# Transposing the first four key tiles on TensorE, two more groups of constant matmuls, and late key tiles one turn later

## The chip, the cores and the metric

One Trainium2 chip, eight NeuronCores, one program on all of them. Each core computes one of the eight batch entries, with no exchange between cores. The metric is device time in microseconds of the slowest core. Cores 0 to 3 are one die, 4 to 7 the other.

## The reference

Per batch entry x is 2048 x 1024 (tokens by features), float32. The weights are int32 (gate and up 3072 x 1024, down 1024 x 3072).

```python
xn = layernorm(x)
logp = log_softmax(xn); p = exp(logp)
kl = sum(p * logp)[:, None] - p @ logp.T      # 2048 x 2048
attn = softmax(-kl)
x = x + attn @ xn + (silu(xn @ wg.T) * (xn @ wu.T)) @ wd.T    # w = int / 127
```

The row term of kl drops out of the softmax. So what the kernel computes for a key tile j and query tiles t is exp(xn_j . p_t + a bias of the key), and the softmax's sum comes from a column of ones beside xn.

## The kernel before

The 2048 tokens are 16 tiles of 128. Everything of the attention stays in SBUF. The work has five stages: a first one that is pipelined over tiles, then attention (L363 to L367), two more groups of scores between the attention groups, and six blocks of gate and up (L390, L404) and down projections (L440), which are dense on TensorE.

The first stage runs in turns k = 0 to 17 (`for k in range(NT + 2)` on TensorE; each engine has its own loop over the same turns). For tile k:

- SP (SyncE) loads x (L253, half tiles for tiles 0 and 1 at L243 and, from ScalarE's queue, L514). A load of tile t waits until tile t - 3 has landed.
- VectorE takes the statistics (L557, L561, L564), ScalarE the reciprocal deviation (`rstd`, L480, L483), VectorE the product of mean and deviation (L569).
- GpSimd writes xn in bf16 (L287), and ScalarE exp of xn in float32 with its sum (`exp_tile`, L491).
- VectorE divides by the sum (`p_tok`, L576 and L583), which gives p in bf16, in one of two buffers.
- xn and p are needed transposed, features on the partitions. For xn a DMA transpose in the crossbar does it, issued by SP (L268), for all 16 tiles. For p tiles 0 to 7 (`EARLY = 8`) TensorE does it against an identity (`transp_p`, eight matmuls at L326 into PSUM bank 4 or 5), and VectorE copies the result to SBUF (`evac_pT`, L590). P tiles 8 to 15 go through the crossbar (L262).

The order on VectorE within turn k is: p of tile k - 1, mean times deviation of tile k, statistics of tile k + 1, the copy of the transposed p tile k - 1. On ScalarE: `rstd(k)`, half of the score evacuations of turn k - 1, `exp_tile(k)`, a logarithm (`neg_lse`), the other half. On TensorE: half of the score units of turn k, `transp_p(k - 1)`, the other half of the units, constant matmuls.

A score unit (`score`, L341) takes one key tile j and two or four query tiles ("quarters"): eight matmuls of 256 or 512 columns. `score_units` plans which units stand in which turn, at most ten quarters in each, and only for key tiles under a limit, `keys`: k - 1 up to turn 6, k - 2 behind it. A unit's first matmul waits for its key tile's transposed xn (`s_xnTd[j]`) and for its p tiles. Turn 3 has units (0, 0, 2) and (1, 0, 2) (key tile, first query tile, quarters), turn 4 (2, 0, 2), turn 5 four units with ten quarters, beginning with (0, 2, 2), the first that needs p tiles 2 and 3.

Constant matmuls (`warm`, L317) multiply zeros into an unused PSUM bank; nothing reads them. There are 24 in front of turn 0 (`WARM = {-1: 24, ...}`), eight at the end of turn 1 and eight at the end of turn 2. The identity is the second DMA in front of turn 0 on SP behind x tile 2 (L256), and TensorE waits for it once, behind the first 24.

Of the kernel before, what the change touches and what calls it, by code (L numbers as in the profile page):

```python
# [30 lines left out]
LAST = [(0, 512, 6), (512, 256, 7), (768, 256, 0)]  # L31

EARLY = 8


WARM = {-1: 24, 1: 8, 2: 8}

QUARTERS = 10

# [1 line left out]
def score_units():  # L41

    done, at = set(), {}
    for k in range(NT + 2):
        at[k], quarters = [], 0
        room = QUARTERS if k <= NT else 8 * NT

        keys = NT if k > NT else max(k - 1 if k <= 6 else k - 2, 0)
        for t0 in (0, 4):
            for j in range(keys):
                halves = [(j, t, 2) for t in (t0, t0 + 2)
                          if (j, t) not in done and t + 1 <= k - 2]
                if len(halves) == 2:
                    halves = [(j, t0, 4)]
                for u in halves:
                    if quarters + u[2] <= room:
                        at[k].append(u)  # L60
                        quarters += u[2]
                        done.update((j, t) for t in range(u[1], u[1] + u[2], 2))
    return at
# [28 lines left out]
def build_nc():  # L92
# [15 lines left out]
    with contextlib.ExitStack() as ctx:  # L108
# [58 lines left out]
        s_exp = sem("exp")  # L167
        s_nls = sem("neg_lse")
        s_m1e = sem("score_ev")
        s_silu = sem("silu")  # L170

        s_pTr = sem("p_tr")
        s_m1 = sem("score")
        s_att = sem("att")
        s_m3 = sem("gateup")
# [53 lines left out]
        def tr_p_bank(t):  # L229
            return (4 + t % 2) * 1024  # L230

        def dc_view(ap, t):
            return ap.rearrange("p (dc t) -> p dc t", dc=NDC)[
                :, :, t * 128:(t + 1) * 128]
# [5 lines left out]
        @block.sync  # L240
        def _(sy):
            for t in range(2):
                sy.dma_start(out=xs(t)[:, 0:512],  # L243
                             in_=x_r[:, t, 0:512]).then_inc(s_xh[t][0], 16)

            def load_x(t):

                if t == 3 or t == 4:
                    sy.wait_ge(s_xh[t - 3][0], 16)
                    sy.wait_ge(s_xh[t - 3][1], 16)  # L250
                elif t > 4:
                    sy.wait_ge(s_x[t - 3], 16)
                sy.dma_start(out=xs(t), in_=x_r[:, t, :]).then_inc(s_x[t], 16)  # L253

            load_x(2)
            sy.dma_start(out=sb_id[:, :], in_=id_hbm[:, :]).then_inc(s_id, 16)  # L256
            for t in range(3, 5):
                load_x(t)
            for k in range(NT + 1):
                if k > EARLY:  # L260
                    sy.wait_ge(s_pc, k)
                    sy.dma_start(  # L262
                        out=dc_view(pT_gu[:, :], k - 1),
                        in_=p_sl(k - 1, 0, D),
                        transpose=True).then_inc(s_pTd[k - 1], 16)
                if k < NT:
                    sy.wait_ge(s_xnc, k + 1)
                    sy.dma_start(  # L268
                        out=dc_view(xnT[:, :], k), in_=xtok_sl(k, 0, D),
                        transpose=True).then_inc(s_xnTd[k], 16)  # L270
                if k + 5 < NT:
                    load_x(k + 5)
            for tt in range(NT - 1):
                sy.wait_ge(s_acc, (NBLK - 1) * NT + tt + 1)
                sy.dma_start(out=o_r[:, tt, :], in_=xs(tt)).then_inc(s_out, 16)
            for i in (0, 2):
                c0, n, _bk = LAST[i]
                sy.wait_ge(s_acc, NBLK * NT + i)
                sy.dma_start(out=o_r[:, NT - 1, c0:c0 + n],
                             in_=xs(NT - 1)[:, c0:c0 + n]).then_inc(s_out, 16)  # L280
            sy.wait_ge(s_out, (NT - 1 + len(LAST)) * 16)
# [31 lines left out]
        def _(te):  # L313
# [6 lines left out]
            def transp_p(t):  # L320
# [6 lines left out]
                                       p_sl(t, dc * 128, 128), sb_id[:, :])  # L327
                ins.then_inc(s_pTr, 1)

            def score(n):  # L330
                j, t0, nt = UNITS[n]
                te.wait_ge(s_xnTd[j], 16)
                for t in new_tiles(n):
                    if t < EARLY:
                        te.wait_ge(s_pTe, t + 1)
# [11 lines left out]
            def attend(ii):  # L347
# [6 lines left out]
                if ii == 0:  # L354

                    te.wait_ge(s_pTe, EARLY)
                if ii == 1:

                    te.wait_ge(s_m1e, NEARLY)
# [91 lines left out]
            for k in range(NT + 2):  # L451
                units = len(UNITS_AT[k])
                before = units // 2
                for _u in range(before):
                    score(n)
                    n += 1
                if 1 <= k <= EARLY:
                    transp_p(k - 1)
                for _u in range(units - before):
                    score(n)  # L460
                    n += 1
                warm(WARM.get(k, 0))
# [14 lines left out]
        def _(a):  # L477
# [8 lines left out]
            def exp_tile(t):  # L486
                a.wait_ge(s_nmr, t + 1)
                if t >= 2:
# [4 lines left out]
                             scale=st_rstd[:, t:t + 1],  # L493
                             accum_out=st_s[:, t:t + 1]).then_inc(s_exp, 1)

            def neg_lse(t):
                a.wait_ge(s_rs, t + 1)
                a.activation(st_nls[:, t:t + 1], st_rs[:, t:t + 1],
# [22 lines left out]
            for k in range(NT + 3):  # L521
                late = len(UNITS_AT.get(k - 1, ()))
                if k < NT:
                    rstd(k)
                for _u in range((late + 1) // 2):
                    evac_score(n)
                    n += 1
# [159 lines left out]
```

## Time and profile before

| | us |
| --- | --- |
| median of 3 runs | 750.52 (749.75 to 752.16) |
| the profiled execution | 750.76 |
| its spans, cores 0 to 3 | 748.3, 749.1, 747.5, 746.6 |
| its spans, cores 4 to 7 | 748.2, 746.1, 747.7, 746.3 |
| TensorE busy on core 1 | 738.6, 99% of the span |
| VectorE, ScalarE, GpSimd busy | 244.1, 124.8, 29.0 |

The profile is of the slowest core, core 1, where no other is named. A span runs from the first to the last instruction of a core; the execution's own time is longer by what lies around it. TensorE's share is so high that only the first slices of the span have idle time. The page says nothing of where the first stage ends, so the timeline has to be read for it, on several cores.

In a timeline row the columns are: start in us, busy time in us, engine, line, operation, result and operands by the program's names, the shape, the number of instructions merged into the row, and in brackets the idle time of the engine before it with what ended it. The busy time of a row of matmuls includes the latency of the last one, so that the next row can start a little before its end. A queue such as SPq issues a DMA; its transfer lands later.

### The profile page before, as it was taken

The page shows a single profiled execution, that of the slowest core. Times are in us where ns is not written, and L with a number is a line of the kernel's source. Part 1 is how long each engine was busy: PE and PEld are TensorE (multiplying, and loading weights), DVE is VectorE, ACT ScalarE, POOL GpSimd, SP SyncE. Part 2 cuts the span into 40 slices and gives each one's busy share as a digit, 9 for nine tenths or more (in the row PEclk, how much of TensorE's full clock was granted, in tenths as well). Part 3 has the DMA queues.
Part 4 walks back from the last instruction along what each step waited for, and adds up shares of the span by engine and source line. Part 5 has one row for each costly group of instructions (what it writes and reads, how often), then busy time and mean ns, then how long its engine had stood idle before and what let it go on. Part 6 is the DMA issues. An engine that isn't in the chain of part 4 may idle for free.

```text
span 749.1 us, 9346 instructions; the slowest of 8 cores (746.1 to 749.1 us)
## 1 busy us (share of the span) xinstructions
PE 738.6 (99%) x3764; PEld 366.3 (49%) x3764; DVE 244.1 (33%) x301; ACT 124.8 (17%) x204; POOL 29.0 (4%) x38
## 2 busy tenths in 40 slices
PE   8999999999999999999999999999999999999997
PEld 3654664664666444444444444444444444444443
DVE  6753020020122111551137211641147111731156
ACT  5776104104100111001110111001110111001100
POOL 2321000000000100000000000000000000000000
PEclk9999999999999999999999999999999999999999
DMA  9997000000600670621024300730043300000037
GB/s 239 245 178 129 1 0 1 1 1 0 97 18 1 95 130 1 107 35 28 1 43 70 58 1 0 113 55 3 0 66 48 56 1 1 0 1 1 1 153 296
DMA packets 33306, 42.58 MB, mean 57 GB/s; under 512 B 26352, under 2 KB 26608, under 8 KB 30960
## 3 DMA queue, kind: packets, MB, share of 16 engines
q0 software_dynamic: 2592, 18.88, 15.9%
q1 hardware_dynamic: 30240, 22.45, 12.5%
q8 instruction: 31, 0.51, 0.3%
q10 hardware_dynamic: 432, 0.66, 0.2%
q14 instruction: 11, 0.09, 0.1%
HBM read 46.17 MB, written 8.39 MB: 73 GB/s over the span
## 4 chain that ended last, share of the span: by engine, by line
PE 94%; DMA 3%; SPq 1%; issue 1%; DVE 1%; POOL 0%; DVEq 0%; POOLq 0%
PE ps L390 22%; PE ps L404 22%; PE ps L440 22%; PE ps L341 12%; PE ps L367 5%; PE ps L363 5%; PE ps L365 5%; DMA xnT<-xntok 2%; SPq L268 1%; DMA x_sb<-x 1%; SPq L262 0%; POOL xntok L287 0%; PE ps L326 0%; PE ps L430 0%; DVE st_bn L561 0%
## 5 line engine op out<-in xcount | busy, mean ns | idle before, releaser
L404 PE MATMUL ps<-xnT,pT_gu 128*128 128x512 bf16 x768 | 173.6, 379 | 0.0
L390 PE MATMUL ps<-xnT,pT_gu 128*128 128x512 bf16 x768 | 173.6, 379 | 0.0
L440 PE MATMUL ps<-ex_hd 128*128 128x512 bf16 x760 | 165.0, 379 | 0.0
L640 DVE TENSOR_TENSOR ex_hd<-scr,ps 128x1024 bf16<-128x1024 f32 x48 | 58.6, 1221 | 279.9 <-ACT scr L542 279.9
L646 DVE SCALAR_TENSOR_TENSOR x_sb<-ps,x_sb 128x1024 f32<-128x1024 f32 x95 | 115.7, 1224 | 41.4 <-PE ps L440 41.4
L404 PEld LDWEIGHTS ps<-xnT,pT_gu 128*128 128x128 bf16 x768 | 75.1, 98 | 90.6
L390 PEld LDWEIGHTS ps<-xnT,pT_gu 128*128 128x128 bf16 x768 | 75.2, 98 | 90.5
L440 PEld LDWEIGHTS ps<-ex_hd 128*128 128x128 bf16 x760 | 74.4, 98 | 89.7
L542 ACT ACTIVATE scr<-ps 128x1024 f32<-128x1024 f32 x48 | 49.2, 1024 | 413.4 <-PE ps L404 413.4
L341 PE MATMUL ps<-pT_gu,xnT 128*128 128x512 bf16 (+1 forms) x584 | 114.0, 357 | 1.9 <-DMA xnT<-xntok 1.9
L341 PEld LDWEIGHTS ps<-pT_gu,xnT 128*128 128x128 bf16 x584 | 57.5, 99 | 55.9 <-issue 2.8
L367 PE MATMUL ps<-xntok,ex_hd 128*128 128x341 bf16 x256 | 78.9, 308 | 0.0
L363 PE MATMUL ps<-xntok,ex_hd 128*128 128x342 bf16 x256 | 78.9, 308 | 0.0
L365 PE MATMUL ps<-xntok,ex_hd 128*128 128x342 bf16 x256 | 78.9, 308 | 0.0
L509 ACT ACTIVATE ex_hd<-ps,st_nls 128x512 bf16<-128x512 f32 (+1 forms) x73 | 45.2, 632 | 98.9 <-PE ps L341 98.7
L597 DVE RECIPROCAL recd<-ps 128x1 f32<-128x1 f32 x16 | 2.7, 168 | 156.7 <-PE ps L367 156.7
L365 PEld LDWEIGHTS ps<-xntok,ex_hd 128*128 128x128 bf16 x256 | 24.9, 97 | 12.9
L363 PEld LDWEIGHTS ps<-xntok,ex_hd 128*128 128x128 bf16 x256 | 24.9, 97 | 12.9
L367 PEld LDWEIGHTS ps<-xntok,ex_hd 128*128 128x128 bf16 x256 | 24.9, 97 | 12.7
L491 ACT ACTIVATE scr<-x_sb,st_nmr,st_rstd 128x1024 f32<-128x1024 f32 x16 | 19.8, 1239 | 11.9 <-DVE st_nmr L569 11.9
L287 POOL TENSOR_SCALAR xntok<-x_sb,st_rstd,st_nmr 128x1024 bf16<-128x1024 f32 x16 | 19.1, 1195 | 44.5 <-DVE st_nmr L569 44.5
L299 POOL DMA_DIRECT2D pT_gu<-wg x6 | 3.3, 557 | 344.8 <-PE ps L404 217.3
(32 smaller groups left out, 125.4 us busy)
## 6 DMA issues: line engine op xcount, KB each, us to landing
o<-x_sb SPq DMA_DIRECT2D x15, 512.0 KB, 2.8
x_sb<-x SPq DMA_DIRECT2D x14, 512.0 KB, 5.9
pT_gu<-wg POOLq DMA_DIRECT2D x6, 1024.0 KB, 10.2
pT_gu<-wu POOLq DMA_DIRECT2D x6, 1024.0 KB, 16.4
ex_hd<-wd POOLq DMA_DIRECT2D x6, 1024.0 KB, 10.1
x_sb<-x ACTq DMA_DIRECT2D x2, 256.0 KB, 4.6
x_sb<-x SPq DMA_DIRECT2D x2, 256.0 KB, 4.5
xnT<-xntok SPq DMA_TRANSPOSE x16, 4.7
```

The costliest lines, as they stand in the source:

```text
L341: ins = te.matmul(bank(SCORE_BANK[n], nt * 128), xnT_sl(dc, j * 128, 128), pT_sl(dc, t0 * 128, nt * 128), start=(dc == 0), stop=(dc == NDC ...
L363: te.matmul(bank(bk, C3), lhsT, xtok_sl(j, 0, C3), start=st_, stop=sp_)
L365: te.matmul(bank(bk + 1, C3), lhsT, xtok_sl(j, C3, C3), start=st_, stop=sp_)
L367: ins = te.matmul(bank(bk + 2, C3 - 1), lhsT, xtok_sl(j, 2 * C3, C3 - 1), start=st_, stop=sp_)
L390: te.matmul(gate[:, q * 512:(q + 1) * 512], wg_sl(b, dc, hcb), xnT_sl(dc, th * 1024 + q * 512, 512), start=(dc == 0), stop=(dc == NDC - 1))
L404: ins = te.matmul(up[:, q * 512:(q + 1) * 512], wu_sl(b, dc, hcb), xnT_sl(dc, th * 1024 + q * 512, 512), start=(dc == 0), stop=(dc == NDC ...
L440: ins = te.matmul(out[:, q * 512:(q + 1) * 512], hact_sl(hcb, tt * 128, 128), wd_sl(b, hcb, q * 512, 512), start=(hcb == 0), stop=(hcb == ...
L491: a.activation(e32_sl(t), xs(t), AF.Exp, bias=st_nmr[:, t:t + 1], scale=st_rstd[:, t:t + 1], accum_out=st_s[:, t:t + 1]).then_inc(s_exp, 1)
L509: a.activation(ex_sl(sg, j, t0 % 4 * 128, nt * 128), bank(SCORE_BANK[n], nt * 128), AF.Exp, bias=st_nls[:, j:j + 1]).then_inc(s_m1e, 1)
L542: a.activation(e32_sl(idx), unit2((2 * idx) % 4), AF.Silu, scale=S127).then_inc(s_silu, 1)
L640: v.tensor_tensor(out=hact_sl(hcb, th * 1024, 1024), in0=e32_sl(idx), in1=unit2((2 * idx + 1) % 4), op=ALU.mult).then_inc(s_hact, 1)
L646: v.scalar_tensor_tensor(out=xs(tt), in0=unit2(tt % 4), scalar=S127SQ, in1=xs(tt), op0=ALU.mult, op1=ALU.add).then_inc(s_acc, 1)
```

## The change

TensorE transposes xn of tiles 0 to 3 as well (`XEARLY = 4`): a new `transp_xn(k)` in turns 0 to 3 stands behind `transp_p(k - 1)` and ahead of the second half of the units, waits for GpSimd's xn of tile k, and writes PSUM bank 2 or 3. ScalarE copies the result to SBUF (`evac_xnT(k - 1)`, between `rstd(k)` and the score evacuations of turn k). SP issues crossbar transposes of xn for tiles 4 to 15 only, and waits for xn only for those.

The constant matmuls become 18 in front of turn 0 and 6, 8, 8 and 8 at the ends of turns 0 to 3, 48 in place of 40. The identity is loaded ahead of x tile 2. From turn 12 on (`LATE = 11`) `keys` is k - 3 in place of k - 2. The units of turns 3 to 11 are the same; turn 12 has (7, 4, 4) and (8, 4, 4) instead of (9, 0, 4) and (7, 4, 4), turns 13 to 16 have key tiles 9 to 12, both halves, and turn 17 the rest. The number of units, 41 in this stage, stays.

```diff
-WARM = {-1: 24, 1: 8, 2: 8}
+WARM = {-1: 18, 0: 6, 1: 8, 2: 8, 3: 8}
+LATE = 11
...
-        keys = NT if k > NT else max(k - 1 if k <= 6 else k - 2, 0)
+        keys = NT if k > NT else max(k - 1 - (k > 6) - (k > LATE), 0)
...
+        def tr_xn_bank(t):
+            return (2 + t % 2) * 1024
...
+            sy.dma_start(out=sb_id[:, :], in_=id_hbm[:, :]).then_inc(s_id, 16)
             load_x(2)
-            sy.dma_start(out=sb_id[:, :], in_=id_hbm[:, :]).then_inc(s_id, 16)
...
-                if k < NT:
+                if XEARLY <= k < NT:
                     sy.wait_ge(s_xnc, k + 1)
...
+            def transp_xn(t):
+                te.wait_ge(s_xnc, t + 1)
+                if t >= 2:
+                    te.wait_ge(s_xnTe, t - 1)
+                for dc in range(NDC):
+                    o = tr_xn_bank(t) + dc * 128
+                    ins = te.transpose(ps_bf[:, o:o + 128],
+                                       xtok_sl(t, dc * 128, 128), sb_id[:, :])
+                ins.then_inc(s_xnTr, 1)
...
-                te.wait_ge(s_xnTd[j], 16)
+                if j < XEARLY:
+                    te.wait_ge(s_xnTe, j + 1)
+                else:
+                    te.wait_ge(s_xnTd[j], 16)
...
                 if 1 <= k <= EARLY:
                     transp_p(k - 1)
+                if k < XEARLY:
+                    transp_xn(k)
...
+            def evac_xnT(t):
+                a.wait_ge(s_xnTr, t + 1)
+                a.activation(dc_view(xnT[:, :], t), tr_view(tr_xn_bank(t)),
+                             AF.Copy).then_inc(s_xnTe, 1)
...
                 if k < NT:
                     rstd(k)
+                if 1 <= k <= XEARLY:
+                    evac_xnT(k - 1)
```

## Rows read from the trace of the kernel before

**Rows 1.** Cores view: span of each core, mean granted clock.

```profile
core 0: 748.3 us, clock 0.997
core 1: 749.1 us, clock 0.997
...
core 3: 746.6 us, clock 1.000
...
core 6: 747.7 us, clock 1.000
```

**Rows 2.** Timeline (start, us, engine, line), first attention matmul: core 0, then core 1.

```profile
78.31 0.31 PE L363 MATMUL ps<-xntok,ex_hd 128*128 128x342 bf16 x1
...
79.34 0.31 PE L363 MATMUL ps<-xntok,ex_hd 128*128 128x342 bf16 x1
```

**Rows 3.** Timeline of TensorE, core 3, 13 to 24 us.

```profile
13.78 1.89 PE L317 MATMUL ps<-ex_hd 128*128 128x512 bf16 x8
15.51 1.04 PE L341 MATMUL ps<-pT_gu,xnT 128*128 128x256 bf16 x8
...
19.79 0.61 PE L326 MATMUL ps<-sb_id,ptile 128*128 128x128 bf16 x8 [1.71 <-DVE ptile L583]
20.24 1.04 PE L341 MATMUL ps<-pT_gu,xnT 128*128 128x256 bf16 x8
21.82 1.91 PE L341 MATMUL ps<-pT_gu,xnT 128*128 128x256 bf16 x16 [0.54 <-DVE pT_gu L590]
```

**Rows 4.** Timeline of the other engines, core 3, same stretch.

```profile
13.44 1.19 POOL L287 TENSOR_SCALAR xntok<-x_sb,st_rstd,st_nmr 128x1024 bf16<-128x1024 f32 x1 [1.95 <-DVE st_nmr L569]
...
14.70 1.22 SPq L268 DMA_TRANSPOSE xnT<-xntok  x1
...
16.57 1.24 ACT L491 ACTIVATE scr<-x_sb,st_nmr,st_rstd 128x1024 f32<-128x1024 f32 x1 [1.12 <-DVE st_nmr L569]
...
18.76 0.75 DVE L583 TENSOR_SCALAR ptile<-scr,st_rs 128x1024 bf16<-128x1024 f32 x1 [0.18 <-DVE st_rs L576]
...
21.01 0.67 DVE L590 COPY pT_gu<-ps 128x1024 bf16<-128x1024 bf16 x1
```

**Rows 5.** Timeline of TensorE, core 0, 0 to 26 us.

```profile
1.95 7.44 PE L317 MATMUL ps<-ex_hd 128*128 128x512 bf16 x24 [1.95 <-DVE ex_hd L617]
11.96 0.61 PE L326 MATMUL ps<-sb_id,ptile 128*128 128x128 bf16 x8 [2.57 <-DVE ptile L583]
12.40 2.96 PE L317 MATMUL ps<-ex_hd 128*128 128x512 bf16 x8
...
21.54 0.61 PE L326 MATMUL ps<-sb_id,ptile 128*128 128x128 bf16 x8 [1.20 <-DVE ptile L583]
...
23.56 1.91 PE L341 MATMUL ps<-pT_gu,xnT 128*128 128x256 bf16 x16 [0.32 <-DVE pT_gu L590]
```

**Rows 6.** Timeline of GpSimd and VectorE, core 0.

```profile
9.45 1.19 POOL L287 TENSOR_SCALAR xntok<-x_sb,st_rstd,st_nmr 128x1024 bf16<-128x1024 f32 x1 [8.75 <-DVE st_nmr L569]
...
13.31 0.66 DVE L590 COPY pT_gu<-ps 128x1024 bf16<-128x1024 bf16 x1
...
15.14 1.20 POOL L287 TENSOR_SCALAR xntok<-x_sb,st_rstd,st_nmr 128x1024 bf16<-128x1024 f32 x1 [1.89 <-DVE st_nmr L569]
```

**Rows 7.** Stretches of core 0; PEclk is the granted clock.

```profile
12.00:14.00 2.00, 2.00 (x14) 1.10 (x15) 1.90 (x5) 1.83 (x5) 1.20 (x1) 0.77 0.99 219
14.00:16.00 2.00, 2.00 (x12) 1.12 (x11) 1.89 (x5) 0.95 (x2) 0.86 (x1) 0.50 1.09 304
```

**Rows 8.** Timeline of TensorE, core 1: two late waits for the crossbar.

```profile
20.78 4.45 PE L341 MATMUL ps<-pT_gu,xnT 128*128 128x256 bf16 x24 [0.59 <-DMA xnT<-xntok]
...
58.63 1.67 PE L341 MATMUL ps<-pT_gu,xnT 128*128 128x512 bf16 x7 [1.26 <-DMA xnT<-xntok]
```

**Rows 9.** Groups of the page: ScalarE evacuation of 1024 PSUM columns.

```profile
L542 ACT ACTIVATE scr<-ps 128x1024 f32<-128x1024 f32 x48 | 49.2, 1024 | 413.4 <-PE ps L404 413.4
```

**Rows 10.** DMA issues, median us to landing: the identity.

```profile
sb_id<-ident SPq DMA_DIRECT2D x1, 32.0 KB, 7.5
```

More of the change, by code:

```diff
@@ L33 @@
 EARLY = 8
-WARM = {-1: 24, 1: 8, 2: 8}
+XEARLY = 4
+WARM = {-1: 18, 0: 6, 1: 8, 2: 8, 3: 8}
+LATE = 11
 QUARTERS = 10
@@ L169, in build_nc @@
         s_m1e = sem("score_ev")
+        s_xnTe = sem("xnT_ev")
         s_silu = sem("silu")
         s_pTr = sem("p_tr")
+        s_xnTr = sem("xn_tr")
         s_m1 = sem("score")
@@ L356, in attend @@
                     te.wait_ge(s_pTe, EARLY)
+                    te.wait_ge(s_xnTe, XEARLY)
                 if ii == 1:
```

## The prediction

> **What bounds the kernel now.** Read the cores view first. The time is that of the slowest core, core 1 here, 0.8 us behind core 0 and 2.5 us behind core 3 [rows 1]. Next take the start of the first attention matmul on each core, the end of the early score phase: 78.31 on core 0 and 79.34 on core 1 [rows 2]. Span less this start is 748.3 - 78.3 = 670.0 on core 0 and 749.1 - 79.3 = 669.8 on core 1. So everything behind the score phase is one fixed block of TensorE work, 670 us long, and a core's time is 670 us plus the moment at which its attention starts. The change touches only the first 80 us.
>
> Within them, read TensorE's timeline backwards for its last wait. On core 3 it ends at 21.82, where the first unit of turn 5 waited for VectorE's copy of the fourth transposed p tile [rows 3]. From there to its attention (746.6 - 670.0 = 76.6) there is no gap: a backlog of about 54.7 us. Core 0 has the same last wait, ending at 23.56 [rows 5], and 78.31 - 23.56 = 54.75. I call this moment the bulk start. On both cores it is one expression: attention starts at the bulk start plus 54.7. What TensorE does or leaves undone before the bulk start is free, as long as it hands over its transposes in time. VectorE's loop over tiles sets the bulk start; its copy at 21.01 on core 3 lets the 21.82 unit go [rows 3, 4].
>
> Core 1 is the exception. Its matmuls from 20.78 on ran at the low clock (24 of them in 4.45 us, where 16 of this shape took 1.91 on core 3), and it lost 1.26 us more in front of 58.63, waiting for the crossbar's transpose of key tile 11 [rows 3, 8]. Without these two it would stand with the other early cores, near 746. Behind it stands core 0, whose x arrived later: its first normalised tile starts at 9.45 [rows 6]. Cores 2, 4 and 6 follow core 0's pattern, and 5 and 7 that of core 3. So a change that cures core 1 alone can win 749.1 - 748.3 = 0.8 us and no more; then core 0 is the slowest.
>
> **The change, part by part.**
>
> *Late key tiles one turn later.* In turns 12 to 16 the same eight quarters of work are done, but key tiles 9 to 13 are first needed two units later, and tiles 14 and 15 one unit later. One four-quarter unit takes about 1.7 us (eight matmuls of 512 columns; the 128 quarters of the phase take 55 us), so the margin grows by 3.4 us, over twice the 1.26 us stall [rows 8]. That stall goes; it gives 1.26 us on core 1, nothing on cores without it. Next late there is nothing: the backlog covers it.
>
> *Crossbar transposes of tiles 0 to 3 removed.* The wait of core 1 for tile 2 at 20.78 goes (0.59 us and the cost of the low clock, about 4.45 less 2.7 = 1.8 us) [rows 8]. SP no longer waits for xn in turns 0 to 3, so x tiles 5 to 8 are asked for as soon as tiles 2 to 5 have landed. Those loads are not awaited anywhere in the rows up to 24 us, so earlier is worth nothing; that they crowd out tiles 2 to 4 costs nothing while those have some 2 us in hand.
>
> *Identity in front of x tile 2.* It took 7.5 us to land [rows 10] from its issue at 2.45, so about 10. Now it has only the halves of tiles 0 and 1 ahead of it. Even if it landed at 10 as before it would be in time on core 0, where xn of tile 0 is ready at 9.45 + 1.26 = 10.7 [rows 4, 6]. On the early cores, some 2 us ahead, it could hold the first transposes for 1.5 us at most, from 8.5 to 10, and not at all if it lands with the tiles ahead of it. I take nothing, as what follows on those cores has to wait until 14.7 in any case (below).
>
> *32 transposes and their copies.* Eight transposes take 0.61 us, 0.45 to the next instruction (19.79 to 20.24) [rows 3]. ScalarE's copy is a form that the trace lacks: 1024 columns out of PSUM took it 1.02 us elsewhere [rows 9]; VectorE's copy of the same shape took 0.67 [rows 4]. I take 1.02, as it is the same engine. It stands between the rstd and the exp of a tile, where ScalarE idled 1.12 us in turn 3 [rows 4]. So it is hidden from turn 2 on. For turn 1, where the loop isn't full yet, the bounds are 0 and the whole 1.02; I take 0.1, near the lower one, as the row of turn 3 is the nearest.
>
> *Where TensorE becomes the bound.* This is the term that decides. Behind each transpose of p, TensorE now waits for GpSimd's xn of the next tile, which VectorE releases only after it has finished that p tile. Then come the transposes, and then eight constant matmuls, 1.73 us (13.78 to 15.51) [rows 3], with the next p tile's transpose queued behind them. Work it out for core 3. GpSimd starts xn of tile 2 at 13.44, and the crossbar could start on it at 14.70, 1.26 later [rows 4]. So TensorE does: transposes of xn at 14.70 (0.45), constants (1.73), first score unit (1.04 busy, 0.88 to the next), transposes of p tile 2 (0.45), of xn tile 3 (0.45), second score unit (0.88), constants behind the third tile, new (1.73). Sum 6.57: the transpose of p tile 3 starts at 21.27, not 19.79 [rows 3]. VectorE copies it 0.71 later (0.61 and a signal) at 21.98 instead of 21.01, and the bulk starts 0.81 after that, as in the rows, at 22.79 instead of 21.82. That is 0.97 us later, and 1.0 to 1.1 with ScalarE's 0.1. VectorE does not hide it, since its copy waits in its queue, and with it the next tile.
>
> The same for core 0: 15.14 + 1.26 + 6.57 = 22.97 against 21.54; bulk start 22.97 + 0.71 + 0.81 = 24.49 against 23.56, so 0.93 later [rows 5, 6]. I take 0.95 with some of ScalarE's term.
>
> *The clock on the late cores.* On core 0 the constants end at 1.95 + 7.44 = 9.39, TensorE idles 2.57 us, and then the eight constants take 2.96 us instead of 1.89 [rows 3, 5]: the granted clock was 0.77 in 12 to 14 us, and 0.50 (1.2 GHz) in 14 to 16 [rows 7]. From the first average the low stretch begins at about 13.1 (0.46 of 2 us, times two, before 14); it lasts past 16, and I take 16.5. In the kernel before it costs nothing, as 1.20 us of idle time follows at 21.54 [rows 5]. Afterwards 18 constants end at about 8.1, and xn of tile 0 is ready at 10.71: 2.6 us idle again, 1.25 us sooner. If the low stretch moves with it, to 11.8 to 15.2, the six new constants end at 13.1, not 12.5, the transposes of p tile 0 take 0.9 and end at 14.0, and VectorE copies at 14.25 what it was ready to copy at 13.31 [rows 6]. It is 0.95 us late, and every tile behind it. Lower bound: 0.4 us, if the stretch ends early; upper bound 1.5, if all six constants and the transposes fall in it. I take 0.95.
>
> Beside this stands a rule of the Trainium skill (TensorE: Matmul & The Clock Gate, Part 4: PE-mode transpose): transposes do not count as activity for the clock gate. No row of the kernel before tells whether it holds here. It speaks against a change that fills idle time with transposes: by the rule the sum is nearer to that of rival C below, and if transposes do count it stays that of the forecast.
>
> **Sum.** Core 0: 748.3 + 0.95 + 0.95 = 750.2. Core 3: 746.6 + 1.0 = 747.6. Core 1: 749.1 - 1.26 - 1.8 + 1.0 = 747.0, about the level of core 3. So core 0's kind is slowest. The profiled execution took 750.76 us with a slowest span of 749.1, so 1.66 us lie around the span: 751.9. It stood 0.24 us above the median of 750.52, so I forecast 751.6, a change of +0.15%. A change of under 0.3% (2.25 us) can't be told from none here.
>
> **The rivals.**
> *A. The late cores keep the full clock.* Then core 0 ends at 749.3 and the time is 749.3 + 1.66 - 0.24 = 750.7. For it: core 6, also late, shows a clock of 1.000 over its span [rows 1]. Against it: 2.6 us of idle time remain. 0.22.
> *B. VectorE's loop, not TensorE, still sets the bulk start* (if the new waits have more slack than I find, or x arrives a little sooner behind the reordered queue). Then only core 1 is cured: 748.3 + 1.66 - 0.24 = 749.7. To be faster by over 0.3% the late cores would have to fall below 746.6, which needs x on core 0 some 1.7 us sooner; the first loads are issued as before, so I give that little. 0.12 for B, 0.06 for the faster case.
> *C. Slower: the low clock hits twice.* If the transposes with the short waits around them leave TensorE looking idle, a second low stretch falls on turns 1 and 2, and again the constants hold back a transpose of p. The place is TensorE between 10.7 and 18 us of core 0's kind, the price 1.5 us for the first stretch at its upper bound and 0.95 to 1.5 for the second: 748.3 + 0.95 + 1.5 + 0.95 to 1.5 = 751.7 to 752.25, a time of 753.1 to 753.7. It decides once p tile 1 comes over 2 us late. From the rows alone, which show no core with two low stretches behind each other, 0.15.
> *D. Nothing changes its place at all* (the warm-up was never short, the extra work vanishes in idle time) is B's time again and is counted there.
>
> **How the numbers follow.** Forecast 0.45 (751.6, by itself 751.1 to 752.2), A 0.22, B 0.12, faster 0.06, C 0.15. The range takes the forecast, A, most of B and the start of C: 749.6 to 753.1. Faster by over 0.3%: 0.06. Slower by over 0.3% (above 752.8): C and the tail of the forecast, 0.17. Within: 0.77.
>
> **What would show it.** Right: no wait for the crossbar on any core up to 80 us; on the early cores no idle time of TensorE from about 14.7 to the bulk start, and VectorE's fourth copy waiting for TensorE; the bulk start near 22.8 on core 3 and 24.5 to 25.5 on core 0; attention 54.7 us behind it; a low clock on some late cores between 11 and 16 us. Wrong: TensorE still waits for p tile 3 at turn 4 (B); the bulk start unmoved; a longer backlog; a core with two low stretches (C); or an arrival of x that differs from the rows.

## The result and the profile after

The changed kernel takes 752.37 us (median) against 750.72 for the kernel before, measured side by side: a ratio of 1.0021 (95% interval 1.0015 to 1.0027), 0.2% slower. Each kernel had 22 runs; one of each (835.9 and 903.5 us) had a die slowed as a whole and is left out of the ratio. The profiled execution took 752.72 us. Span and granted clock of four of its cores (the four left out lie between 747.9 and 748.8 us, at 0.999 or 1.000):

```profile
...
core 1: 748.6 us, clock 0.999
...
core 3: 749.1 us, clock 0.999
...
core 5: 751.1 us, clock 0.997
...
core 7: 747.6 us, clock 0.998
```

Against [rows 1] two things have changed. The cores lie closer together, seven within 1.5 us. And one core stands 2 us behind all others, with the lowest clock. This is not peculiar to this execution: one core or a few stand apart in most of them. Over the runs of the kernel after, the median core ends at 748.6 us, where the kernel before has 747.5 to 747.6. The slowest core ends at 750.6 or later in 17 of 21 runs, and in all of these its mean clock is 0.998 or less.

From the page of core 5, the busy time of the engines and the score matmuls with the idle time in front of them, and behind it the row of the score matmuls on the page of before (core 1):

```profile
PE 740.5 (99%) x3804; PEld 369.0 (49%) x3804; DVE 244.6 (33%) x301; ACT 128.4 (17%) x208; POOL 29.0 (4%) x38
...
L363 PE MATMUL ps<-pT_gu,xnT 128*128 128x512 bf16 (+1 forms) x584 | 112.3, 353 | 0.1
```

```profile
L341 PE MATMUL ps<-pT_gu,xnT 128*128 128x512 bf16 (+1 forms) x584 | 114.0, 357 | 1.9 <-DMA xnT<-xntok 1.9
```

TensorE does 1.9 us more than the 738.6 of before, and the idle time in front of the score matmuls has gone from 1.9 us to 0.1: the two waits for the crossbar of [rows 8] are no more, and no other core waits for it. The time went up all the same.

TensorE's timeline of core 3, a late core at the full clock, turns 2 to 4 (compare [rows 3]):

```profile
16.67 0.61 PE L345 MATMUL ps<-sb_id,xntok 128*128 128x128 bf16 x8 [0.42 <-POOL xntok L296]
17.11 1.89 PE L326 MATMUL ps<-ex_hd 128*128 128x512 bf16 x8
18.84 1.04 PE L363 MATMUL ps<-pT_gu,xnT 128*128 128x256 bf16 x8
19.71 0.61 PE L335 MATMUL ps<-sb_id,ptile 128*128 128x128 bf16 x8
20.16 0.61 PE L345 MATMUL ps<-sb_id,xntok 128*128 128x128 bf16 x8
20.60 1.04 PE L363 MATMUL ps<-pT_gu,xnT 128*128 128x256 bf16 x8
21.48 1.89 PE L326 MATMUL ps<-ex_hd 128*128 128x512 bf16 x8
23.20 0.61 PE L335 MATMUL ps<-sb_id,ptile 128*128 128x128 bf16 x8
23.65 3.01 PE L363 MATMUL ps<-pT_gu,xnT 128*128 128x256 bf16 x24
```

Line 326 is now the constants, 335 the transposes of p, 345 those of xn, 363 the scores. There is a wait of 0.42 us for GpSimd's xn in turn 2, and behind it an almost solid block of work up to the bulk. The wait for p tile 3, 1.71 us in [rows 3], is gone. The last row merges three units: 24 matmuls in 3.01 us, where eight take 1.04 and sixteen 1.91, so 24 without a gap would take 2.78. The 0.2 us too many is the wait of the second unit for VectorE's copy. The bulk start is therefore read from that copy, which starts at 23.92 (below), plus the 0.81 us that lie between the two in [rows 3, 4] (21.01 to 21.82): 24.7. VectorE's copies of the transposed p tiles 1, 2 and 3 on the same core show who waits now; behind them stand the first two of these copies in the kernel before, also on core 3:

```profile
16.47 0.67 DVE L622 COPY pT_gu<-ps 128x1024 bf16<-128x1024 bf16 x1
...
20.43 0.69 DVE L622 COPY pT_gu<-ps 128x1024 bf16<-128x1024 bf16 x1 [0.71 <-PE ps L335]
...
23.92 0.69 DVE L622 COPY pT_gu<-ps 128x1024 bf16<-128x1024 bf16 x1 [0.23 <-PE ps L335]
```

```profile
14.69 0.67 DVE L590 COPY pT_gu<-ps 128x1024 bf16<-128x1024 bf16 x1
...
17.85 0.67 DVE L590 COPY pT_gu<-ps 128x1024 bf16<-128x1024 bf16 x1
```

The distance from copy to copy is 3.96 us and then 3.49. In the kernel before the same tiles had 3.16 and 3.16 on core 3 (14.69, 17.85, 21.01), of which [rows 4] shows the last. So VectorE's loop loses 0.80 us at tile 2 and 0.33 at tile 3, both times waiting for TensorE. ScalarE's copy of transposed xn, whose form the trace of before lacked:

```profile
17.37 1.02 ACT L523 ACTIVATE xnT<-ps 128x1024 bf16<-128x1024 bf16 x1
```

It took 1.02 us, as [rows 9] suggested, and the exp behind it starts at 18.35, when VectorE has made its operands ready: hidden.

To compare cores whose x arrives at different times, take the distance from GpSimd's first xn to the first attention matmul. Before, it was 68.7 to 68.9 us on the late cores 0, 2, 4 and 6 (core 0: 78.31 - 9.45, [rows 2, 6]). After, it is 69.8 on cores 1 and 3, which are late and at the full clock, 70.1 on core 6, also late, and 71.15 on core 5. First xn and first attention matmul, core 3 and then core 5:

```profile
9.53 1.19 POOL L296 TENSOR_SCALAR xntok<-x_sb,st_rstd,st_nmr 128x1024 bf16<-128x1024 f32 x1 [8.83 <-DVE st_nmr L601]
...
79.36 0.31 PE L386 MATMUL ps<-xntok,ex_hd 128*128 128x342 bf16 x1
...
10.16 1.19 POOL L296 TENSOR_SCALAR xntok<-x_sb,st_rstd,st_nmr 128x1024 bf16<-128x1024 f32 x1 [9.46 <-DVE st_nmr L601]
...
81.31 0.31 PE L386 MATMUL ps<-xntok,ex_hd 128*128 128x342 bf16 x1
```

That is 1.0 us for late cores, and 1.3 more for the core at the low clock. The early cores 0, 2, 4 and 7 have 70.2 to 71.3, against 68.8 to 69.2 on the early cores 3, 5 and 7 before. They lose more than 1.0, but end at 748.5 or sooner and do not set the time. Their x tile 1 came later: VectorE waited 0.4 to 1.5 us for it, where it had waited 0.2 to 0.6 before.

Core 5's first us on TensorE, and VectorE's first copy:

```profile
1.95 5.76 PE L326 MATMUL ps<-ex_hd 128*128 128x512 bf16 x18 [1.95 <-DVE ex_hd L649]
11.49 0.61 PE L345 MATMUL ps<-sb_id,xntok 128*128 128x128 bf16 x8 [3.78 <-POOL xntok L296]
11.93 2.42 PE L326 MATMUL ps<-ex_hd 128*128 128x512 bf16 x6
14.14 1.06 PE L335 MATMUL ps<-sb_id,ptile 128*128 128x128 bf16 x8
...
25.60 3.01 PE L363 MATMUL ps<-pT_gu,xnT 128*128 128x256 bf16 x24
```

```profile
15.31 0.69 DVE L622 COPY pT_gu<-ps 128x1024 bf16<-128x1024 bf16 x1 [1.21 <-PE ps L335]
```

After the 18 constants TensorE idles 3.78 us. The granted clock is 0.5, the lower of its two levels, from 12.3 to 15.7 us (0.57 on average in 12 to 14 and 0.58 in 14 to 16). The six new constants take 2.42 us, where they take 1.46 at the full clock, and the transposes of p tile 0 take 1.06 where they took 0.61. VectorE's first copy comes 5.15 us behind the first xn (15.31 - 10.16), against 3.85 on cores 1 and 3. The 1.30 us stay to the end of the phase: the fourth copy starts at 25.87, so the bulk start is 26.7, and attention starts at 81.31.

### The profile page after: what moved, and what is told of

The parts are those of the page before. It is cut to its first block, busy times and chain, and to the rows that moved or that the text cites. A ratio compares the mean times of both kernels' runs of the same rounds, so it can differ in the third digit from the quotient of the medians.

```text
span 751.1 us, 9433 instructions; the slowest of 8 cores (747.6 to 751.1 us)
## 1 busy us (share of the span) xinstructions
PE 740.5 (99%) x3804; PEld 369.0 (49%) x3804; DVE 244.6 (33%) x301; ACT 128.4 (17%) x208; POOL 29.0 (4%) x38
## 4 chain that ended last, share of the span: by engine, by line
PE 97%; DMA 1%; issue 0%; POOL 0%; DVE 0%; ACT 0%; DVEq 0%; POOLq 0%; ACTq 0%
PE ps L427 22%; PE ps L413 22%; PE ps L463 22%; PE ps L363 15%; PE ps L390 5%; PE ps L386 5%; PE ps L388 5%; DMA x_sb<-x 1%; PE ps L326 1%; PE ps L335 0%; POOL xntok L296 0%; PE ps L453 0%; PE ps L345 0%; DVE st_bn L593 0%; DVE x_sb L684 0%
## 5 line engine op out<-in xcount | busy, mean ns | idle before, releaser
L574 ACT ACTIVATE scr<-ps 128x1024 f32<-128x1024 f32 x48 | 49.2, 1024 | 413.4 <-PE ps L427 413.4
L363 PE MATMUL ps<-pT_gu,xnT 128*128 128x512 bf16 (+1 forms) x584 | 112.3, 353 | 0.1
L296 POOL TENSOR_SCALAR xntok<-x_sb,st_rstd,st_nmr 128x1024 bf16<-128x1024 f32 x16 | 19.1, 1195 | 45.7 <-DVE st_nmr L601 45.7
```

What stands on the lines that cost most here:

```text
L363: ins = te.matmul(bank(SCORE_BANK[n], nt * 128), xnT_sl(dc, j * 128, 128), pT_sl(dc, t0 * 128, nt * 128), start=(dc == 0), stop=(dc == NDC ...
L574: a.activation(e32_sl(idx), unit2((2 * idx) % 4), AF.Silu, scale=S127).then_inc(s_silu, 1)
```

## The experiments

Each was measured side by side with the kernel before; the medians of that were 750.2 to 750.5. All ratios are to the kernel before, with their 95% interval.

### Without the constants behind the third tile

```diff
-WARM = {-1: 18, 0: 6, 1: 8, 2: 8, 3: 8}
+WARM = {-1: 18, 0: 6, 1: 8, 2: 8}
```

> The kernel after without the eight constant matmuls behind the third tile (turn 3). Theory T, TensorE is the bound of the bulk start through those eight: the transpose of p tile 3 starts 1.4 to 1.7 us sooner, now waits for VectorE again, and the bulk start comes 0.9 to 1.1 us sooner against the same first xn; the time falls by about 1.0 us against the kernel after, to about the kernel before plus 0.5 us or less (late cores can still meet the low clock). Rival V, VectorE's loop sets the bulk start in the kernel after too, and the loss comes from elsewhere: no change of the bulk start, idle time of TensorE in its place.

Measured: 751.93 us, 1.0016 (1.0007 to 1.0026). TensorE of core 1 (early, full clock), then VectorE's copies of p tiles 1 to 3 on the same core:

```profile
20.22 0.61 PE L335 MATMUL ps<-sb_id,ptile 128*128 128x128 bf16 x8 [0.73 <-DVE ptile L615]
...
22.28 1.91 PE L363 MATMUL ps<-pT_gu,xnT 128*128 128x256 bf16 x16 [0.57 <-DVE pT_gu L622]
```

```profile
14.32 0.67 DVE L622 COPY pT_gu<-ps 128x1024 bf16<-128x1024 bf16 x1
...
18.28 0.69 DVE L622 COPY pT_gu<-ps 128x1024 bf16<-128x1024 bf16 x1 [0.71 <-PE ps L335]
...
21.46 0.67 DVE L622 COPY pT_gu<-ps 128x1024 bf16<-128x1024 bf16 x1
```

The wait for p tile 3 is back (0.73 us), and the wait for VectorE's copy (0.57). The last gap is 3.18 again, so theory T holds for turn 3: its constants cost 0.3 us. But the gap before it is still 3.96. Of the 1.1 us that VectorE's loop loses, most is lost one turn earlier, in the queue of turns 2 and 3, and I had credited all of it to the constants behind the third tile. The expectation of 0.9 to 1.1 us missed for that reason. The median core ends 0.5 us sooner (748.1), but in nine of eleven runs the slowest core is still at 749.6 or later. In the profile it is core 5 (751.6), an early core on which VectorE waited 2.97 us for x tile 2, with a low stretch behind it from 18.4 us.

### Twice as many constants there

```diff
-WARM = {-1: 18, 0: 6, 1: 8, 2: 8, 3: 8}
+WARM = {-1: 18, 0: 6, 1: 8, 2: 8, 3: 16}
```

> The kernel after with 16 constant matmuls behind the third tile in place of eight. Theory T: TensorE has nothing in hand there, so the whole 1.73 us shows: 752.4 becomes about 754.1. Rival V: some of it is hidden, less than 1.2 us shows.

Measured: 752.69 us, 1.0038 (1.0024 to 1.0051). VectorE's copies of p tiles 2 and 3, core 0:

```profile
18.30 0.69 DVE L622 COPY pT_gu<-ps 128x1024 bf16<-128x1024 bf16 x1 [0.72 <-PE ps L335]
...
23.52 0.69 DVE L622 COPY pT_gu<-ps 128x1024 bf16<-128x1024 bf16 x1 [1.95 <-PE ps L335]
```

The gap is 5.22 us, 1.73 more than the 3.49 of the kernel after, and VectorE waits 1.95 us for TensorE: the whole of the added constants shows once turn 3 is the bound. The median core moved by nearly as much, from 748.6 to 750.2. The time rose by less: the median by 0.3 us, the ratio by 0.17%, which is 1.3 us, with intervals that overlap on only five runs. In three of the five the slowest core ended at 750.8 to 751.1, close to the median core, and in two at 751.9 and 752.5; the profile is the latter, with one core of eight, the slowest, at the low clock (from 10.8 us). It is such a core that sets the time of the kernel after. That the other three runs had none is not shown, as they have no trace. The expectation, 1.7 us more, was nearly right for the median core and too high for the slowest.

### Late key tiles one turn later, alone

```diff
-        keys = NT if k > NT else max(k - 1 if k <= 6 else k - 2, 0)
+        keys = NT if k > NT else max(k - 1 - (k > 6) - (k > 11), 0)
```

> The kernel before with the one edit that key tiles are used one turn later from turn 12 on. If the crossbar wait of tile 11 decides the slowest core in some executions only: 0 to 0.8 us faster than the kernel before, about 0.3 in the median, and no wait for the crossbar behind 40 us. A rival, that the wait only moves to a later key tile: a wait of about 1 us for tile 13 to 15 and no change of the time.

On the kernel before. Measured: 750.54 us, 1.0004 (0.9995 to 1.0013): no change that can be told from none. In the profile no core waits for the crossbar behind 40 us, so the edit does what it says, and the wait did not move to a later tile. With or without it the median is the same: the stall of core 1 in [rows 8] is not what sets it. How often the kernel before has this stall is not known, as one execution of it has a trace.

### The transposes on TensorE, without added constants

```diff
-WARM = {-1: 18, 0: 6, 1: 8, 2: 8, 3: 8}
+WARM = {-1: 24, 1: 8, 2: 8}
-LATE = 11
+LATE = 99
```

> The kernel after with the constants of the kernel before (24 ahead, eight behind tiles 1 and 2) and its planning of key tiles; what stays is the transposes of xn of four tiles on TensorE and the identity ahead of x tile 2. By theory T, transposes alone cost TensorE 0.9 us up to the bulk start, in idle time: bulk start within 0.2 us of the kernel before, time within 0.5 us of it. If the transposes and their waits are themselves the loss (rival), 1 us or more slower.

Measured: 751.81 us, 1.0020 (1.0011 to 1.0029). The rival was right. VectorE's gap at tile 2 is 3.96 us on core 0, as in the kernel after, with no constant added. TensorE's wait for xn of tile 2 in front of the eight constants of turn 2 is enough. And five of the eight cores show a low clock between 11.8 and 19.1 us: the added waits in turn 1 (0.57 for p, 0.83 for xn on the late cores) come on top of the idle time in front of the first transposes. Whether they are what brings the low clock was not tested by itself.

### The identity behind x tile 2

```diff
-            sy.dma_start(out=sb_id[:, :], in_=id_hbm[:, :]).then_inc(s_id, 16)
             load_x(2)
+            sy.dma_start(out=sb_id[:, :], in_=id_hbm[:, :]).then_inc(s_id, 16)
```

> The kernel after with the identity behind x tile 2 again. In the profiles of the four kernels with the identity ahead, x tile 2 lands up to 12.9 us and VectorE waited for it on 6 of 32 cores; with the identity behind, on none of 16. Theory X: the order costs x tile 2 about 1 us. It lands by 10.2 on most cores, VectorE waits for it on none or one, and the median falls by 0.3 to 0.6 us against the kernel after. Rival: the landing varies by itself; no change of the time, waits for tile 2 as before.

Measured: 753.25 us, 1.0042 (1.0030 to 1.0055), the slowest of all. TensorE on core 3:

```profile
13.02 1.01 PE L345 MATMUL ps<-sb_id,xntok 128*128 128x128 bf16 x8 [5.70 <-DMA sb_id<-ident]
13.83 2.77 PE L326 MATMUL ps<-ex_hd 128*128 128x512 bf16 x6
```

Neither the theory nor the rival had this in it. The identity landed 6.9 to 10.3 us after its issue at 2.4, where it had landed 5.9 to 7.3 us after an issue at 2.0 in the kernel after. TensorE's first transposes of xn waited for it on every core, 1.8 us or more, 5.70 us here. Two low stretches followed, 6.8 us together, and six constants took 2.77 us. VectorE also waited for x tile 2 on two cores of eight (0.3 and 1.1 us). So the order of these two DMAs is not what makes tile 2 late. In the nine kernels profiled with the identity ahead of it on SP's queue, tile 2 was awaited on 15 of 72 cores, the kernel after among them; the two with the transposes of xn in the crossbar show no such wait on 16 cores. One cause can be ruled out, that SP now asks for later tiles sooner: a load waits for the one three tiles ahead of it, and on core 1 of the kernel after tile 2 landed at 11.07 us and tile 5 was asked for at 11.14. Why tile 2 is late oftener stays open.

### Constants ahead of the transposes of xn

```diff
                 if 1 <= k <= EARLY:
                     transp_p(k - 1)
+                warm(WARM.get(k, 0))
                 if k < XEARLY:
                     transp_xn(k)
                 for _u in range(units - before):
                     score(n)
                     n += 1
-                warm(WARM.get(k, 0))
```

> The kernel after with each turn's constants moved ahead of the transposes of xn (in turn 3 also ahead of the second score unit), none added or removed. Theory T says that the loss comes from a wait for xn with the constants queued behind it: in turn 2 the constants then fill the wait of 0.4 to 0.5 us, so the bulk start comes 0.4 to 0.6 us sooner against the same first xn, the time about 0.4 us lower. In turn 1 the same on the early cores. Rival: if only the amount of work counts, nothing changes.

Measured: 750.31 us, 0.9999 (0.9989 to 1.0008). Not a single instruction is added or removed, and the whole loss of time is gone; ten runs lie between 750.25 and 750.61. TensorE on core 1, a late one, then VectorE's copies of p tiles 2 and 3:

```profile
9.15 1.46 PE L326 MATMUL ps<-ex_hd 128*128 128x512 bf16 x6 [1.10 <-DMA sb_id<-ident]
10.96 0.61 PE L345 MATMUL ps<-sb_id,xntok 128*128 128x128 bf16 x8 [0.36 <-POOL xntok L296]
12.13 0.61 PE L335 MATMUL ps<-sb_id,ptile 128*128 128x128 bf16 x8 [0.56 <-DVE ptile L615]
12.57 1.89 PE L326 MATMUL ps<-ex_hd 128*128 128x512 bf16 x8
14.30 0.61 PE L345 MATMUL ps<-sb_id,xntok 128*128 128x128 bf16 x8
...
24.00 1.91 PE L363 MATMUL ps<-pT_gu,xnT 128*128 128x256 bf16 x16 [0.32 <-DVE pT_gu L622]
```

```profile
20.03 0.67 DVE L622 COPY pT_gu<-ps 128x1024 bf16<-128x1024 bf16 x1
...
23.19 0.67 DVE L622 COPY pT_gu<-ps 128x1024 bf16<-128x1024 bf16 x1
```

The constants (L326) now fill the time in which GpSimd makes xn: no wait for xn in turns 1 and 2, where core 1 of the kernel after waited 0.26 and 0.42. VectorE's gap at tile 2 falls from 3.96 to 3.47, that at tile 3 from 3.49 to 3.16, and the bulk start at 24.00 waits for VectorE again. It comes 0.8 us sooner against the first xn, where 0.4 to 0.6 was expected; 0.3 is still lost at tile 2, against the kernel before. From the first xn to attention it is 69.31 us, 0.5 less than after: some of the gain is lost again behind the bulk start. The time fell by more, 2 us against the kernel after (1.7 when each is taken against the kernel before as measured beside it). The rest is the clock: no core of the profile has a low stretch near the start, and in all ten runs each core's mean clock is 0.999 or 1.000, the slowest core at 748.7 to 749.1.

### Transposes in place of constants

```diff
-                warm(WARM.get(k, 0))
+                for _i in range(4 * WARM.get(k, 0)):
+                    te.transpose(ps_bf[:, 7 * 1024:7 * 1024 + 128],
+                                 ex_sl(1, NT - 1, 0, 128), sb_id[:, :])
```

> The kernel after with the constants at the ends of turns 0 to 3 replaced by transposes (four for one matmul of 512 columns, into the same unused bank); the 18 ahead stay. From about 8.5 to 17 us TensorE then does nothing but transposes. If transposes don't count as activity for the clock, the granted clock falls to 0.5 on nearly every core between 12 and 20 us; if they count like matmuls, on one or two cores as in the kernel after, and the time stays within 0.3%.

Measured: 751.59 us, 1.0018 (1.0007 to 1.0029). Timeline of TensorE on core 0 (L488 is the filling), and its stretches (length, TensorE busy, then granted clock, DMA share, GB/s):

```profile
9.94 0.61 PE L345 MATMUL ps<-sb_id,xntok 128*128 128x128 bf16 x8 [1.04 <-POOL xntok L296]
10.38 1.50 PE L488 MATMUL ps<-sb_id,ex_hd 128*128 128x128 bf16 x24
...
12.98 1.95 PE L488 MATMUL ps<-sb_id,ex_hd 128*128 128x128 bf16 x32
```

```profile
12.00:14.00 2.00, 1.79 (x33) 1.00 0.72 211
14.00:16.00 2.00, 1.63 (x30) 1.00 0.84 211
16.00:18.00 2.00, 2.00 (x40) 1.00 0.97 324
```

From 9.94 to 17.98 us TensorE did nothing but transposes, and the clock stayed at 1.00, on all eight cores of this profile. Transposes held the full clock here as the constants do. The rule that I cited from the Trainium skill (TensorE: Matmul & The Clock Gate, Part 4: PE-mode transpose) says the opposite, and this run's trace disagrees with it. The sum of the prediction did not use it. In five of the other runs, which have no trace, the slowest core ended at 750.0 to 750.5 with a mean clock of 0.998 or 0.999, so it may have met the low clock there. Whether transposes raise the clock from the low level was not tested.

### 24 constants ahead, none in turn 0

```diff
-WARM = {-1: 18, 0: 6, 1: 8, 2: 8, 3: 8}
+WARM = {-1: 24, 1: 8, 2: 8, 3: 8}
```

> The kernel after with the six constants of turn 0 moved to the front: 24 ahead, none in turn 0, the rest as it is. If the low clock of the late cores comes from the idle time in front of the first transpose of xn, this shortens it by 1.3 us: fewer cores at the low clock and the median 0.3 to 1 us lower. Rival: the idle time only moves behind the first transposes, where nothing fills it now; as many cores at the low clock as with 24 ahead and none elsewhere, and no gain.

Measured: 752.69 us, 1.0031 (1.0019 to 1.0043): the rival. Four of eight cores had the low clock, core 1 for 6.8 us from 11.7. The idle time in front of the first transposes fell (2.10 us on core 1), but waits of 0.56 us for p and 0.42 for xn now stand behind them (0.83 for xn on two other cores), where the six constants had been.

### Versions meant to beat both

The first takes up useful work in place of constants: `keys` is k in turns 3 and 4, so that key tile 2 comes in turn 3 and key tile 3 in turn 4 for p tiles 0 and 1. It has 25 constants ahead, 4 in turn 1 and 4 in turn 2, and the identity on ScalarE's queue. In all four versions of this section the constants stand ahead of the second half of the units and the transposes of xn behind it (in turn 3 ahead of its last unit), which the edits below leave out.

```diff
-WARM = {-1: 18, 0: 6, 1: 8, 2: 8, 3: 8}
+WARM = {-1: 25, 1: 4, 2: 4}
-        keys = NT if k > NT else max(k - 1 - (k > 6) - (k > LATE), 0)
+        keys = NT if k > NT else max(k - (k > 4) - (k > 6) - (k > LATE), 0)
```

> A version meant to beat both, with what the runs so far say: 25 constants ahead and none in turn 0 (fewer late cores at the low clock), 4 and 4 in turns 1 and 2 and ahead of the transposes of xn, none in turn 3; useful score units in their place (key tile 2 for p tiles 0 and 1 already in turn 3, key tile 3 in turn 4), so that 0.88 us of the backlog is done ahead of the bulk start; identity on ScalarE's queue, x tile 2 first on SP's. Bulk start as in the kernel before against the first xn, backlog 53.8 in place of 54.7: 0.9 us under the kernel before, 749.7. Rival: with fewer constants more cores meet the low clock and it gives that back: 750.5 or more.

Measured: 751.26 us, 1.0011 (1.0002 to 1.0020), between the kernel before and the kernel after. From the first xn to attention it is 68.5 us on the late cores 0 and 6, 0.8 less than with the constants first, so the unit moved ahead of the bulk pays there. The identity landed after x tile 2 and held TensorE on three cores.

The second has the identity back on SP's queue and 24, 8 and 5 constants:

```diff
-WARM = {-1: 25, 1: 4, 2: 4}
+WARM = {-1: 24, 1: 8, 2: 5}
```

> The constants placed as in the run with the constants first, but fewer (24 ahead, 8 in turn 1, 5 in turn 2, none in turn 3), useful units in their place (key tile 2 in turn 3, key tile 3 in turn 4), identity ahead of x tile 2. With the clock held as there: bulk start as in the kernel before, backlog 0.88 us shorter, less what of it VectorE's loop takes back: 749.5 (0.8 to 0.9 us under the run with the constants first). Rival: with no constants in turn 3 the clock falls on some cores at 18 to 22 us as it did on core 1 before: 750.5 or more.

Measured: 751.33 us, 1.0012 (1.0003 to 1.0021). TensorE, core 0:

```profile
10.40 0.61 PE L345 MATMUL ps<-sb_id,xntok 128*128 128x128 bf16 x8 [1.46 <-POOL xntok L296]
11.57 0.61 PE L335 MATMUL ps<-sb_id,ptile 128*128 128x128 bf16 x8 [0.56 <-DVE ptile L617]
12.02 3.47 PE L326 MATMUL ps<-ex_hd 128*128 128x512 bf16 x8
```

Six cores of the profile end between 746.7 and 748.0, and cores 0 and 5 at 749.5, both with 3.4 us of low clock (here from 12.2; eight constants take 3.47 us in place of 1.89). In front of it lie 1.46 and 0.56 us of idle time. The low clock does not come in turn 3, as the rival had it, but from the start.

The third has x tile 2 on ScalarE's queue:

```diff
-            load_x(2)
...
+            a.dma_start(out=xs(2), in_=x_r[:, 2, :]).then_inc(s_x[2], 16)
```

> The version before with x tile 2 issued from ScalarE's queue, behind its two halves, in place of behind the identity. If x tile 2 comes late because it stands behind the identity on SP's queue, it lands 0.5 to 1 us sooner and VectorE doesn't wait for it: 749.2. If the two queues share what the memory gives, no change, or tile 1 is late instead.

Measured: 751.01 us, 1.0011 (1.0002 to 1.0020). Tile 2 landed 7.2 to 8.9 us after its issue, no sooner, and was awaited on two cores: no effect that shows.

The last fills the early gap further:

```diff
-WARM = {-1: 24, 1: 8, 2: 5}
+WARM = {-1: 27, 1: 8, 2: 6}
```

> The second version meant to beat both, with 27 constants ahead in place of 24 and 6 in turn 2 in place of 5. If what costs it is the idle time of the late cores in front of the first transposes, 0.65 us less of it brings fewer cores to the low clock, and the early cores pay nothing, since their first copy falls due at 11.2 us: 750.0, and slowest cores at the full clock below 748.6. Rival: the low clock comes from the waits behind the first transposes (0.57 us in turn 1), which stay: no gain on 751.2.

Measured: 749.95 us, 1.0003 (0.9994 to 1.0012), 1.4 us below the second version. TensorE, core 5, a late one:

```profile
10.55 0.61 PE L345 MATMUL ps<-sb_id,xntok 128*128 128x128 bf16 x8 [0.69 <-POOL xntok L296]
11.72 0.61 PE L335 MATMUL ps<-sb_id,ptile 128*128 128x128 bf16 x8 [0.56 <-DVE ptile L617]
```

The wait in front of the first transposes is down to 0.69 us, and no core of this profile has a low clock near the start. Eight of eleven runs took 749.6 to 750.2; the other three took 751.2 to 751.7, with one or two cores at 749.5 to 750.1. That fits the idle time ahead of the first transposes as the lever, which three more constants shortened. It is not shown by itself, since one constant more in turn 2 went in with them. And the version does not beat the kernel before: the ratio is 1.0003, and its interval spans 1. What the moved unit saves is partly waited out again: 0.68 us at the bulk start and 0.54 in turn 5, both on VectorE, whose copy of tile 4 now comes later.

## Why the prediction was right, point by point

**The sum.** Forecast +0.15%, measured +0.21%; 751.6 us forecast, 752.37 measured, inside the range. In us the change was to be 1.1 and is 1.65; the two terms below were both a little larger than the 0.95 that each was given, and the kernel before, measured beside it, took 750.72 and not 750.52.

**The fixed block.** Right. Attention starts 54.6 us behind the bulk start in the kernel after (core 3: 24.7 to 79.36; forecast 54.7), and the span ends 669.8 us after that.

**TensorE becomes the bound.** Right in its size: 0.95 forecast on the late cores, 1.0 measured. The transposes of p tile 3 were to start 1.4 to 1.5 us later; they start 1.6 later against the first xn (23.20 - 9.53 on core 3 after, 21.54 - 9.45 on core 0 before, [rows 5, 6]). VectorE's fourth copy was to be 0.97 us late and is 1.1. The prediction did not separate the shares within this term, and my first expectation put them wrongly: the constants behind the third tile are 0.33 us of it, the wait for xn with the constants of turn 2 queued behind it 0.80. The run with the constants first shows that order alone makes most of this: it took back 0.8 of the 1.1 us without an instruction less.

**The clock on the late cores.** Right: forecast 0.95 us (0.4 to 1.5), measured 1.30 on core 5, in the place named, between 12.3 and 15.7 us, by the mechanism named, the six new constants and the transposes behind them at half speed. It was a little under-sized: the six constants took 0.96 us more than at the full clock, where the working had 0.6. Which cores are late is not fixed, as I had taken from one profile (0, 2, 4 and 6); after the change it was 1, 3, 5 and 6. Of these four only core 5 met the low clock. So the forecast treated as certain for one kind of core what is a chance for each late core, and the number came out because with eight cores in each run one nearly always meets it (the 17 of 21 runs above). This is why the slowest core moved by more than the median core did (1.1 us). That part of the agreement is luck.

**ScalarE's copy.** Right, 1.02 us and hidden.

**Late key tiles and core 1.** The late stall went, as forecast, and the median took no notice. The cost of its low stretch at 20.78 was put too high: 24 such matmuls take 2.8 us without a gap and not 2.7, and 3.01 in the kernel after, so it was 1.4 to 1.7 us and not 1.8. This core was not the slowest in the sum, so nothing hangs on it.

**The identity.** For the kernel after the step held. The identity landed at 7.9 to 9.3 us and held TensorE on two early cores, 0 and 4, by 1.4 and 1.3 us, under the 1.5 of the forecast. It cost them nothing: VectorE's first copy there, at 12.09 and 12.67, follows its own statistics without idle time. What did not hold is the reason, that a landing at 10 as before would do no harm on core 0's kind. With the identity behind x tile 2 it landed at 9.3 to 12.8 us and held the late cores by 3.4 to 5.7. VectorE's first copy then came 5.7 to 8.3 us behind the first xn, where 3.85 is the least, and all four met the low clock; the time was 753.25. The 10 us came from one profile and were no bound, and the prediction priced only the first transposes and not what is queued behind them: six constants and the transposes of p.

**Loads of x.** Here the step failed, though not on the cores that set the time. The prediction said that tiles 2 to 4 had some 2 us in hand. In the kernel before tile 2 had 1.7 us on core 0 (landed at 10.1, taken up at 11.8), but 0.8 on core 3, an early one (9.3 and 10.1). In the kernel after VectorE waited 0.47 us for tile 2 on core 2, and up to 3.0 us in the profiles of its variants, and the early cores waited longer for tile 1, which the prediction did not consider. The cause was not found.

**The rivals.** A (late cores keep the clock, 750.7) is what the quickest run looks like: 750.76, with every core's mean clock at 0.999 or 1.000. B fell: VectorE's loop waits for TensorE. C, two low stretches behind each other, did occur on single cores: in the kernels with 24 constants ahead, with the transposes alone and with the identity behind. In the runs of the kernel after, one core once reached 753.0 (754.57 us); that run has no trace.

## What to carry to other kernels

In a queue that is served in order, put filler work ahead of a wait that is certain to come, never behind it: the same instructions in the other order gave back the whole 0.2%. Before adding work "in idle time", follow the loop that hands over to the bulk, and ask for each added wait what is queued behind it, since that is what comes late. Where the time is that of the slowest of eight cores, read the clock of every core: a half-speed stretch cost nothing in the kernel before, whose cores waited behind it anyway, and shows in nearly every run of the kernel after, whose cores do not.

## What the runs showed that was not expected

Transposes on TensorE held the full clock just as matmuls do: eight microseconds of nothing else but waits of 0.4 us and less on core 0, clock 1.00.

The same 2.0 us of idle time on a late core was followed by the low clock when it lay between 8.9 and 11.6 us (1.46 and 0.56 us, the second version), and not when it was spread from 8.1 to 12.1 (1.10, 0.36 and 0.56 us, the constants first). In ten runs of the latter no core's mean clock fell below 0.999. That the spreading is the reason was not tested by itself, and one comparison speaks against it: on core 6 of the first version 1.30 and 0.57 us of idle time between 9.6 and 12.1 us were followed by the full clock, while core 5 of the second, with 1.36 and 0.57, met the low one. The moment at which the clock first rose differs from core to core as well: in the kernel before the first 24 constants took 8.26 us on core 6, the late core that kept the full clock, and 6.95 to 7.44 on the three that lost it. No run holds that fixed.

A queue order that looks harmless, 32 KB ahead of or behind 512 KB, moved the landing of the small one by 1 to 3 us and the kernel by 0.1 to 0.2% (753.25 us against 752.37; 1.0042 against 1.0021).
